# GNN kernel, last pass: the place where VectorE works out the values of its semaphore waits

### What is the reference?

```python
exp_e = jnp.exp(e)
denom = jax.ops.segment_sum(exp_e, src, num_segments=N)
att = exp_e / denom[src]
out = jax.ops.segment_sum(hi * att, dst, num_segments=N)
```

### Which lines change?

The values of the waits in `weights_of` get names and are worked out by `compute_val`, one behind each of the first four L1924 instructions, ahead of the register load. The waits themselves stay where they were, in the same order, and both waits on the fetches use one value.

```diff
                 dve.wait_ge(looked_up, group + 1)
+                act_made, pool_made, fetched = len(HOT_ACT) * (group + 1), len(HOT_POOL) * (group + 1), 16 * (lap + 1)
+                reduced = own.base + own.k + 1
+                due = {0: act_made, 1: pool_made, 2: fetched, 3: reduced}
                 for j in LOOKED:
                     of = ps[4 + 2 * s + j // QUAD][:, (j % QUAD) * HI:(j % QUAD + 1) * HI]
                     ins = dve.scalar_tensor_tensor(chosen[:, j, :], iota_f[:, 0:HI], hi_t[:, ds(group * HALF + j, 1)], of,
                                                    ALU.is_equal, ALU.mult, accum_out=rden_ones[:, s, 0, j:j + 1])
+                    if j in due:
+                        dve.compute_val(due[j])
                 own.add(ins)
                 given = exp_rel_4[:, :, :, ds(TPI + group * HALF, HALF)]
                 dve.lower_ap(given)
                 windows = load_sums_at(added_next * HALF) if added_next is not None else None
-                dve.wait_ge(hot_act, len(HOT_ACT) * (group + 1))
-                dve.wait_ge(hot_pool, len(HOT_POOL) * (group + 1))
+                dve.wait_ge(hot_act, act_made)
+                dve.wait_ge(hot_pool, pool_made)
                 for k in range(FETCHES):
-                    dve.wait_ge(rden_in[s * FETCHES + k], 16 * (lap + 1))
-                own.wait()
+                    dve.wait_ge(rden_in[s * FETCHES + k], fetched)
+                dve.wait_ge(dve_own, reduced)
```

### What does the profiler show before the change?

One profiled execution on the slowest core, in us unless ns is written; L12 is line 12 of the kernel. 1 busy time (PEld: TensorE's weight loads), 2 busy tenths in 40 slices (PEclk: granted clock), 3 DMA queues, 4 the chain that ended last, 5 costly groups with the idle time before them and its releaser, 6 DMA issues.

```text
span 9179.2 us, 186109 instructions
## 1 busy us (share of the span) xinstructions
PE 5447.9 (59%) x27323; PEld 4458.7 (49%) x27324; DVE 4855.4 (53%) x15156; ACT 1529.4 (17%) x4710; POOL 6781.7 (74%) x7245
## 2 busy tenths in 40 slices
PE   4555555564555555555555555567777777777776
PEld 3333333343333333343333333466666666766665
DVE  4343434333444444444444444477777777778888
ACT  0000000010000000010000000022222222267777
POOL 5777777756777777767777777667777777778886
PEclk6555555565555555565555555588888888889997
DMA  3222222222222222232222222266666666644444
GB/s 96 55 56 55 55 55 55 55 70 54 56 56 56 56 56 56 56 78 56 56 56 56 56 56 56 73 174 182 181 181 180 182 181 181 180 132 141 140 141 134
DMA packets 953871, 882.98 MB, mean 96 GB/s; under 512 B 269736, under 2 KB 801255, under 8 KB 953077
## 3 DMA queue, kind: packets, MB, share of 16 engines
q0 software_dynamic: 235024, 507.32, 21.4%
q1 hardware_dynamic: 635555, 264.92, 10.5%
q10 hardware_dynamic: 82514, 104.22, 4.0%
HBM read 734.23 MB, written 138.81 MB: 95 GB/s over the span
## 4 chain that ended last, share of the span: by engine, by line
POOL 47%; issue 25%; SPq 11%; DVE 7%; PE 3%; ACT 2%; DMA 2%; DVEq 1%; ACTq 1%; POOLq 1%
POOL rows L838 39%; SPq L617 8%; POOL work L838 6%; DVE agg L1653 3%; SPq L612 3%; POOL hot L838 2%; DVE big L1924 2%; ACT hot L1109 1%; PE psum L1384 1%; SPq L591 1%; DMA rows<-table_g,idx_now 1%; PE psum L1245 1%; PE psum L1259 1%; PE psum L1273 1%; ACTq L997 0%
## 5 line engine op out<-in xcount | busy, mean ns | idle before, releaser
L1245 PE MATMUL psum<-work,rows 128*128 128x128 f32 (+1 forms) x9264 | 2897.2, 469 | 2760.1 <-DMA rows<-table_g,idx_now 1408.7
L1245 PEld LDWEIGHTS psum<-work,rows 128*128 128x128 f32 x9264 | 2206.3, 320 | 3451.0 <-DMA rows<-table_g,idx_now 1091.5
L838 POOL DMA_INDIRECT rows<-table_g,idx_now x3038 | 2868.6, 944 | 1045.7 <-issue 1011.5
L1676 DVE TENSOR_TENSOR agg<-agg,psum 128x128 f32 x4704 | 1347.9, 287 | 2110.8 <-PE psum L1245 1683.5
L838 POOL DMA_INDIRECT rows<-in_x,idx_now x1519 | 1434.5, 944 | 499.1 <-issue 456.0
L1663 DVE TENSOR_TENSOR work<-psum,exp_rel 128x512 f32<-128x512 f32 x1176 | 809.3, 688 | 623.8 <-issue 538.4
L838 POOL DMA_INDIRECT rows<-table_p,idx_now x784 | 758.0, 967 | 250.7 <-issue 249.8
L1384 PE MATMUL psum<-rows,hot 128*128 128x128 f32 x3328 | 658.0, 325 | 226.3 <-ACT hot L1109 198.9
L1342 PE MATMUL psum<-big,work 128*128 x3136 | 715.4, 315 | 109.6 <-ACT work L1071 82.5
L838 POOL DMA_INDIRECT work<-table_p,idx_now x588 | 569.2, 968 | 179.3 <-issue 178.4
L1384 PEld LDWEIGHTS psum<-rows,hot 128*128 128x128 f32 x3328 | 494.3, 206 | 371.9 <-ACT hot L1109 297.4
(11 more groups left out here) (213 smaller groups left out, 5468.8 us busy)
## 6 DMA issues: line engine op xcount, KB each, us to landing
rows<-x_of SPq DMA_DIRECT2D x415, 256.0 KB, 2.9
rows<-table_g ACTq DMA_DIRECT2D x3200, 0.5 KB
rows<-table_g SPq DMA_DIRECT2D x3200, 0.5 KB
work<-rel_rows ACTq DMA_DIRECT2D x196, 256.0 KB, 3.7
x_of<-rows SPq DMA_DIRECT2D x196, 256.0 KB, 4.2
single<-table_g ACTq DMA_DIRECT2D x3072, 0.5 KB
single<-table_g SPq DMA_DIRECT2D x3072, 0.5 KB
rows<-table_g,idx_now POOLq DMA_INDIRECT x3038
```

The source lines that it names most:

```text
L838: pool.indirect_dma_start(out=to, out_offset=None, in_=table, in_offset=bass.IndirectOffsetOnAxis(ap=idx_now[:, at:at + 1], axis=0)) \
L1245: ins = pe.matmul(sums_at(q, t % QUAD, wide), row, span_hot[q][:, t % QUAD, 0:wide], start=True, stop=True)
L1676: dve.tensor_tensor(to, to, sums_at(q, j), ALU.add).then_inc(added[j], 1)
```

### How long did it take before?

| | us |
|---|---|
| median of 3 runs | 9181.37 |
| profiled execution | 9180.94 |
| its span in the trace | 9179.2 |
| GpSimd busy over the span | 6781.7 (74%) |
| VectorE busy | 4855.4 (53%) |
| TensorE matmul busy | 5447.9 (59%) |
| ScalarE busy | 1529.4 (17%) |

### Did it help?

The kernel needs nearly the same time, 0.2% less.

The changed kernel takes 9160.7 us (median of 15 runs, 9154.51 to 9164.78), the kernel before in the same rounds 9179.05 us (15 runs, 9174.87 to 9183.59): a ratio of 0.998, 95% interval 0.9972 to 0.9988, or 18.4 us less. The profiled execution of the changed kernel has a span of 9163.0 us.

The account below looks back on a forecast made before the run. The prediction took VectorE and GpSimd to bound the last pass by turns. Of 0.37 us saved a turn, capped at 0.44 us by GpSimd, it took 0.34 us; over 102 turns 35 us, giving 9146 us, range 9128 to 9174 us.

Parts of the forecast that it names:

- VectorE and GpSimd bound the pass by turns: Last pass: VectorE idles only ahead of the weights, 0.57 us a group; GpSimd waits about once a turn, 0.56 us.
- what the prediction called faster: Whole kernel: faster by over 0.2%, given a chance of 0.74.
- so about 0.37 us of it is the working out of values: Gap ahead of the weights: 0.50 us in the loop against 0.13 us behind it, 0.37 us for working out values.
- The first wait held VectorE's queue: Shown group: the queue stood until ScalarE ended, 0.58 us ahead of the weights; later values were worked out only then.
- Done ahead, among lookups that keep the engine busy, they hide there: Lookups: values worked out there hide, shortening VectorE's chain by 0.37 us in at least one group of a turn.
- In the other group ... I count little: Group of a turn where ScalarE is early: the queue may be busy throughout, so little gain was counted.
- GpSimd's cap: Last pass: GpSimd can't go below 2 x 4.94 = 9.88 us a turn, capping the gain at 0.44 us, 45 us in all.
- The rival with a slower kernel: Lookups: each value delays one, delays exceeding savings by 0.1 us a turn, 9191 us; no chance of its own given.

### Why was the prediction right in its range and wrong in its reason?

The main cause of the measured outcome: the change took instructions out of VectorE's queue, it hid none. A turn of the last pass has 52 register, semaphore, load and branch instructions of that queue before and 47 after, because working out a wait's value next to a lookup lets it be joined with the address of the next lookup in one instruction: seven register instructions go, and two semaphore instructions come, as waits that rode on them need their own. With the same values at the same places, but each in an instruction of its own, a turn has 54 and took 10.45 us, longer than before the change. That both waits on the fetches share a value took no instruction away: that kernel has it too, and as many register instructions as the kernel before. A turn fell from 10.31 to 10.12 us, and 102 turns make 18 us of the 18.4 us measured (9179.05 to 9160.70 us, ratio 0.998, 0.9972 to 0.9988).

Point by point:

- The prediction said that VectorE and GpSimd bound the pass by turns and that VectorE's gap ahead of the weights reaches GpSimd. The second is right, and so is the direction: the gap fell from 0.57 to 0.44 us a group and the turn with it. The first is not: GpSimd started 0.3 us behind the end of the weights in both groups, before and after, so VectorE set the pace in both. The time lies in the range of 9128 to 9174 us; the forecast was 35 us of gain, the measured one is 18.4 us, 0.2% (0.12 to 0.28%), on the edge of what the prediction called faster. With the mechanism wrong, that the range held is in part luck.
- The step that failed: "so about 0.37 us of it is the working out of values", from 0.50 us of gap in the loop and 0.13 us behind it, where the values are constants. Behind the loop the addresses of lookups and operand are constants as well, so the queue has no register work among the lookups and runs far enough ahead to hide its 0.6 us load too: there the load starts 0.40 us behind the first lookup's start and ends at 9115.49 us, 0.51 us ahead of the last lookup's end, where in the loop it starts 1.00 us behind and ends 0.09 us after the last lookup has ended. The comparison priced all of the queue's work, not four values. What the change took off is 0.15 us in the first group of a turn and 0.11 us in the second. With the load moved ahead of the lookups the gap is 0.13 us in the loop too, at the price of 0.8 to 1.1 us of idle time ahead of them.
- "The first wait held VectorE's queue", until ScalarE ended, was wrong. In the kernel before, the register load ends at 8606.11 us and ScalarE at 8605.94 us; the wait was fulfilled before the queue reached it. With one value worked out behind that wait a turn took 10.19 us, with the same value ahead of it 10.20 us.
- "Done ahead, among lookups that keep the engine busy, they hide there" was wrong as well. With all values at the lookups but not joined with the addresses, the kernel took 1.0014 of the kernel before (1.0031 with waits that kept them apart), and the gaps were 0.21 and 0.16 us wider than in the changed kernel. Joined but left behind the lookups, it still had 0.13 of the 0.18 us a turn. The gain follows the number of queue instructions, wherever between the first lookup and the weights they stand; one cost about 0.08 us among the lookups and 0.09 us behind the load.
- "In the other group ... I count little" gave the gain to the group in which ScalarE ends late, the second of a turn, and so to the wrong one. The first group of a turn gained more (0.15 us) than the second, because five instructions stood between the load and the weights there and four in the second; two are left in both.
- GpSimd's cap was set at 4.94 us a group, from a group in which it starts "with no wait". It did wait there: before the change GpSimd started 0.30 us behind the weights' end in both groups (8802.84 us behind 8802.54 us), the profile only called the idle time "issue". After, the same stretch takes 4.83 us. The cap showed in another form than forecast, by contention: in the second group the comparison now runs into the end of GpSimd's fetch and takes 0.51 us in place of 0.42 us, which eats 0.08 of the 0.26 us that the gaps gave. Moving it behind two adds took the changed kernel from 9160.7 to 9144.8 us (a turn from 10.12 to 10.00 us), while on the kernel before the same move gave 0.9994.
- The rival with a slower kernel, in which the queue has no slack among the lookups, had the right mechanism and the wrong sign. Not joined, the values at the lookups cost 0.14 us a turn (10.45 us against 10.31 us before), near the 0.1 us that this rival named; it didn't come to that only since they were joined.

Open: how GpSimd's fetch stretches the comparison, and why the comparison then ends 0.19 us behind it. The kernel before, too, was not run with GpSimd's matrices halved; that VectorE set its pace is read from its trace alone.

### What carries over to other kernels?

When an engine waits for its own instructions at a gap that nothing in the profile explains, count what its queue does there and add up the pace (here 0.08 to 0.09 us for each register or semaphore instruction, 0.6 us for a register load) from the last point at which the queue had no lead. Moving such work earlier within that stretch gives nothing; taking instructions away, or joining them, does. Look in the trace whether the instructions that an edit was to add or to move are there: here a kernel was written with four more values for the queue to work out, and they never came; what had changed was that the others were no longer joined. And before an undisturbed place of the same kernel is used as the price of one thing, look at what else is missing there: here the constants behind the loop had removed the addresses too.

### What did the runs show of the hardware that was not expected?

- A register load of eight values from SBUF keeps VectorE's queue for 0.593 to 0.612 us in the loops of all kernels here, wherever it stands, and no other record of the queue lies in it. The Trainium skill, in "DMA: Bandwidth & Descriptors", section "Latency and other measured facts", has a floor of about 600 ns for `tensor_load`; with that the trace agrees.
- VectorE's comparison of 768 int16 values (0.42 us alone) and GpSimd disturb each other both ways. At the end of a fetch the comparison is stretched to 0.51 us and ends 0.20 us behind it; inside GpSimd's matrices it leaves itself at 0.41 us and stretches three of them from 2.34 to 2.54 us in one group and from 2.36 to 2.50 us in the other. The Trainium skill, in "SBUF — State Buffer", section "SBUF: two separate sides", has VectorE and GpSimd share a pair of ports that one instruction holds to its end, where VectorE's is in a 2-port mode or has two SBUF inputs; whether the comparison is in such a mode, no run here shows. The stretches fit a shared resource, which is not shown either. In the kernel before, however, the comparison ran over the last 0.20 us of a fetch and took 0.42 us all the same, so a hold over the whole fetch is not what this trace shows.
- A group's eight adds keep a pace of 0.32 us at a length of 0.286 us, and the queue's next record starts only 0.015 us behind an add's start (the last add at 8604.299 us, the next record at 8604.314 us). So the queue comes to the lookups without a lead; the kernel with the load ahead of the lookups paid for it with 84 us against the kernel before.
- A wait that was fulfilled long before, carried by a register instruction, still delayed it by 0.015 to 0.019 us: eight of them are 0.13 us of the 0.14 us by which two kernels with the same queue instructions differ a turn.
